# A graph layer that turns and multiplies one matrix twice: loads asked for on TensorE's progress, products in groups of four, a re-ordered front and end

## The chip, the core and the metric

The kernel runs on one core of one Trainium2 chip. Its engines are TensorE (PE, with its weight loads listed as PEld), VectorE (DVE), ScalarE (ACT), GpSimd (POOL) and SyncE (SP), which here only asks for transfers. The metric is the time of one execution in microseconds of device time; lower is better. Times are medians of runs; the rows below come from one profiled execution.

## The reference

`x` is 5120 x 64, `adj` is 5120 x 5120, all in fp32.

```python
u = par_u[0] * par_u[1] * (diag_u[:, None] * ego_u @ W_u) + ego_u    # first 2048 rows
i = par_i[0] * par_i[1] * (diag_i[:, None] * ego_i @ W_i) + ego_i    # other 3072 rows
e = concatenate([u, i])
h = adj @ (adj.T @ e)
out = (h - mean(h)) * rsqrt(var(h) + 1e-5) * ln_gamma + ln_beta + x   # over the 64 columns
x = layernorm(x + out)
```

## The kernel before

The matrix is read once, in 11 blocks of columns (b = 0 to 10): blocks 0 and 1 of 256 columns, the others of 512. A block comes in ten transfers, `loads` s = 0 to 9, of 512 rows each; a load of a wide block has 1 MB. Two halves of `ring` hold two wide blocks at a time, so that block b takes the place of block b - 2.

Each block is used twice. First `multiply(b, s)` (line 638) gathers `y = adj.T e` for the block's columns over its ten loads, eight matmuls a load. Then y is transposed on DVE (`turn_y`, line 499) and copied four times over into `y_rep` (`copy_y`, line 371, on ACT; for narrow blocks half of it on DVE, line 504). Second, `product(b, k)` (line 677) multiplies y into the block turned around: DVE turns the block by 32 x 32 squares (`turn`, line 489), a slot of 64 columns of half the rows at a time, and one slot feeds 16 matmuls. A narrow block has eight slots, a wide one sixteen; the first half of them (chunk 0) belongs to the first 2560 rows of h, the second (chunk 1) to the others. Four slots fit into `turned` (R = 4), so DVE can be four slots ahead of TensorE; the last slots go to a part of `ring` that is free by then.

The sums of a chunk stand in four PSUM banks. ACT moves them to `h_new` (`move_sums`, line 384) and POOL adds them to `h_sums` (line 313) before the next chunk may start in the same banks (`sums_left`).

The order on TensorE is written out by hand at the end of the program: `behind(b, ...)` names the loads that are multiplied there, `chunk(b, c)` the products. From block 2 on, one chunk of eight products stands between five loads of the next block. The queues are in order: whatever waits holds up everything behind it on its engine. SP asks for the loads in order; from block 3 on it waits, load by load, only until DVE has turned the chunk of block b - 2 that lies where the load goes (`t_ready`, line 272).

The front computes e in five batches of 1024 rows: x is transposed and multiplied by the weights (lines 614 and 623); DVE scales the result (462), adds x (467), sums each row (471) and scales the sum to a mean (473); POOL takes the mean off (288). Rows of e are centred, so that h needs no centring later. DVE then prepares two constants of the end (lines 512 and 513, `tail_ready`).

The end works on four groups of panels, `NORM`. For each: `turn_h` (691) turns h back and multiplies by gamma, ACT squares, `sum_squares` (699), a root on ACT, then on DVE the inverse (526), the scaling (544) and the addition of x (`add_c`; groups 0 and 1 on POOL, line 329); the second normalisation has a square, a row sum (554), a root, an inverse (558) and a scaling (`scale_z`; groups 0 to 2 on POOL, line 334). The last sums, chunk 1 of block 10, are added on DVE by four instructions (line 574), and groups 2 and 3 wait for all four.

## Time and profile before

| | |
|---|---|
| median of 3 runs | 411.73 us (411.66 to 416.04) |
| the profiled execution's own time | 414.31 us |
| its span, first to last instruction | 412.5 us |
| TensorE busy in it | 389.0 us |
| VectorE busy in it | 265.5 us |
| mean granted clock of TensorE | 0.973 |

The span is 1.81 us shorter than the profiled execution's time; what lies outside it is start and end of the program. Matmuls are pipelined and the records of each fp32 `matmul` are two weight loads and two matmuls, so that eight matmuls of a load show as x16, and a slot's 16 as x32.

### The profile page before, as it was taken

To read this page: it belongs to the slowest core of one execution; us is meant where nothing else is said; L and a number is where in the kernel's file an instruction comes from. 1 tells how busy PE (TensorE), PEld (TensorE's weight loads), DVE (VectorE), ACT (ScalarE), POOL (GpSimd) and SP (SyncE) were. 2 spreads that over 40 slices of the span, in tenths; PEclk is the share of its full clock that TensorE was granted. 3 is DMA by queue.
4 is the path that set the end of the run, shared out by engine and by line. 5 is a ranking of instruction groups with operands and counts; after the bars stand their busy time and mean duration, and the time that the engine had idled before them with its cause. 6 is when DMAs were issued, how large, how long until landed. Compare 5 with 4: busy or idle time off the path is not lost.

```text
span 412.5 us, 15127 instructions
## 1 busy us (share of the span) xinstructions
PE 389.0 (94%) x7046; PEld 260.3 (63%) x7046; DVE 265.5 (64%) x258; ACT 107.8 (26%) x267; POOL 92.3 (22%) x105
## 2 busy tenths in 40 slices
PE   7969999979999999999999999999999999999981
PEld 6856766555666656665666666556566656666771
DVE  2996750591376484948558493946749483999555
ACT  2112220701340161143016113401611340153232
POOL 0310030203058303204030411403041130303232
PEclk9998999998999999999999999999999999999975
DMA  8999999999267959795886979598697969000003
GB/s 251 348 349 362 385 386 386 386 384 387 104 224 289 310 207 378 246 388 195 327 305 214 377 244 387 174 349 287 229 331 252 390 227 336 2 4 5 2 27 102
DMA packets 61300, 108.63 MB, mean 263 GB/s; under 512 B 2219, under 2 KB 15148, under 8 KB 61238
## 3 DMA queue, kind: packets, MB, share of 16 engines
q1 hardware_dynamic: 60784, 107.49, 73.2%
q8 instruction: 55, 0.90, 0.9%
q10 hardware_dynamic: 454, 0.19, 0.2%
q14 instruction: 7, 0.06, 0.0%
HBM read 106.35 MB, written 1.31 MB: 261 GB/s over the span
## 4 chain that ended last, share of the span: by engine, by line
PE 82%; DVE 10%; issue 2%; ACT 2%; DMA 1%; POOL 0%; ACTq 0%; DVEq 0%
PE psum L638 40%; PE psum L677 39%; DVE turned L489 5%; ACT y_rep L371 2%; PE psum L691 2%; PE psum L699 1%; DMA ring<-in_weights_dram 1%; DVE e_all L467 1%; DVE stat L471 1%; DVE ring L462 1%; DVE stat L520 0%; DVE h_sums L574 0%; POOL h_sums L313 0%; DVE x_all L563 0%; DVE y_rep L554 0%
## 5 line engine op out<-in xcount | busy, mean ns | idle before, releaser
L489 DVE STREAM_TRANSPOSE turned<-ring 128x1280 f32<-128x1280 f32 x136 | 192.6, 1477 | 63.2 <-PE psum L677 63.1
L638 PE MATMUL psum<-ring,e_all 128*64 128x256 f32 (+1 forms) x1760 | 180.0, 363 | 1.4 <-POOL e_all L288 0.6
L677 PE MATMUL psum<-turned,y_rep 32*64 32x320 f32 x4352 | 160.3, 434 | 8.1 <-issue 4.7
L638 PEld LDWEIGHTS psum<-ring,e_all 128*64 128x64 f32 x1760 | 120.6, 138 | 61.7 <-issue 12.5
L677 PEld LDWEIGHTS psum<-turned,y_rep 32*64 32x64 f32 x4352 | 99.3, 133 | 65.2 <-issue 16.8
L313 POOL TENSOR_TENSOR h_sums<-h_new,h_sums 128x320 f32<-128x320 f32 x76 | 63.6, 870 | 280.6 <-ACT h_new L384 280.6
L371 ACT COPY y_rep<-y_own 32x256 f32<-32x256 f32 (+1 forms) x160 | 62.7, 392 | 94.8 <-DVE y_own L499 92.9
L384 ACT COPY h_new<-psum 128x320 f32<-128x320 f32 x76 | 30.5, 428 | 166.8 <-PE psum L677 146.7
L499 DVE STREAM_TRANSPOSE y_own<-psum 128x256 f32<-128x256 f32 (+1 forms) x11 | 4.6, 418 | 61.3 <-PE psum L638 61.3
L489 DVE STREAM_TRANSPOSE ring<-ring 128x1280 f32<-128x1280 f32 x24 | 33.7, 1473 | 0.3
L677 PE MATMUL psum<-ring,y_rep 32*64 32x320 f32 x768 | 26.6, 429 | 0.0
L677 PEld LDWEIGHTS psum<-ring,y_rep 32*64 32x64 f32 x768 | 16.8, 132 | 8.7 <-DVE ring L489 0.4
L288 POOL TENSOR_TENSOR e_all<-e_all,stat 128x512 f32<-128x512 f32 x5 | 5.2, 1043 | 18.2 <-DVE stat L473 18.2
L691 PE MATMUL psum<-gc,h_sums 128*128 128x128 f32 x40 | 6.6, 329 | 1.8 <-DVE h_sums L574 1.8
L691 PEld LDWEIGHTS psum<-gc,h_sums 128*128 128x128 f32 x40 | 5.9, 232 | 2.9 <-DVE h_sums L574 2.4
L699 PEld LDWEIGHTS psum<-ones,turned 128*128 128x128 f32 x40 | 6.8, 262 | 0.5 <-issue 0.5
L623 PE MATMUL psum<-ring 128*128 128x128 f32 x40 | 5.5, 280 | 1.5 <-DMA ring<-in_weights_dram 1.5
L699 PE MATMUL psum<-ones,turned 128*128 128x2 f32 x40 | 6.7, 295 | 0.0
L297 POOL TENSOR_TENSOR x_all<-x_all,vec_sb 128x512 f32<-128x512 f32 x5 | 6.2, 1283 | 0.0
L334 POOL TENSOR_TENSOR x_all<-x_all,y_rep 128x768 f32<-128x768 f32 (+1 forms) x3 | 4.0, 1329 | 9.7 <-DVE y_rep L558 9.7
L623 PEld LDWEIGHTS psum<-ring 128*128 128x128 f32 x40 | 4.9, 191 | 1.9 <-DMA ring<-in_weights_dram 1.7
L378 ACT COPY h_sums<-psum 128x320 f32<-128x320 f32 x8 | 2.8, 440 | 11.0 <-PE psum L677 11.0
(52 smaller groups left out, 77.4 us busy)
## 6 DMA issues: line engine op xcount, KB each, us to landing
ring<-in_adj_dram SPq DMA_DIRECT2D x90, 1024.0 KB, 11.3
ring<-in_adj_dram SPq DMA_DIRECT2D x20, 512.0 KB, 9.2
x_all<-in_x_dram SPq DMA_DIRECT2D x5, 256.0 KB, 6.1
out_dram<-x_all SPq DMA_DIRECT2D x2, 384.0 KB, 2.5
out_dram<-x_all SPq DMA_DIRECT2D x2, 256.0 KB, 2.4
ring<-in_constants_dram ACTq DMA_DIRECT2D x1, 96.0 KB, 3.2
ring<-in_weights_dram ACTq DMA_DIRECT2D x2, 32.0 KB, 4.4
ring<-in_diags_dram ACTq DMA_DIRECT2D x1, 20.0 KB
```

Of the source, the lines that this page charges most:

```text
L288: nc.gpsimd.tensor_tensor(e_k, e_k, on_rows(e_sum[k % 2]), ALU.add).then_inc(e_ready, 1)
L297: nc.gpsimd.tensor_tensor(by_panel(x_batch(k)), by_panel(x_batch(k)), on_panels(beta_sb, BATCH), ALU.add).then_inc(x2_ready, 1)
L313: nc.gpsimd.tensor_tensor(to, h_new[n % 2][:, :].rearrange("p (t i) -> p t i", i=Q), to, ALU.add).then_inc(h_added, 1)
L371: last = nc.scalar.copy(y_to(b, c, dh, g), y_of(b, c, dh))
L384: nc.scalar.copy(h_new[n % 2][:, :].rearrange("p (t i) -> p t i", i=Q), sums_in(b, chunk, g)).then_inc(h_moved, 1)
L489: nc.vector.transpose(slot(n).rearrange("p (m t i) -> p t m i", i=Q, m=GA), of.rearrange("p t (m j) -> p t m j", j=Q)).then_inc(t_ready, 1)
L499: nc.vector.transpose(y_own[:, 0:WIDTH[b] // 2], y_ps(b)[:, 0:WIDTH[b] // 2]).then_inc(y_turned, 1)
L623: mm = pe.matmul(xw_ps[k % 2][:, j * P:(j + 1) * P], xt_sb[k % 2][:, j * P:(j + 1) * P], w2[:, g * P:(g + 1) * P], start=True, stop=True)
L638: mm = pe.matmul(y_ps(b)[D * c:D * (c + 1), 0:cols], e_all[:, t * D:(t + 1) * D], panels(b)[:, t, cols * c:cols * (c + 1)], start=(t == 0) ...
L677: mm = pe.matmul(h_ps(b, chunk)[g][D * h:D * (h + 1), 0:PW], y_rep[b % 2][rows, m * D:(m + 1) * D], by_half[rows, i, h], start=(m == 0), s ...
L691: mm = pe.matmul(g_ps(k)[:, i * P:(i + 1) * P], h_sums[:, at:at + P], gc2[:, :], start=True, stop=True)
L699: mm = pe.matmul(ss_ps(k)[:, 2 * i:2 * i + 2], sq_all[:, at:at + P], ones2[:, :], start=True, stop=True)
```

## The change

It does these things:

- **Loads.** From block 5 on SP waits before most loads for a mark of TensorE's progress, beside the old wait: for `a_used`, which counts the loads that TensorE has begun to multiply (from block 4 on), or for `t_used`, the count of slots used. Loads 1, 2, 3 of block b are asked for as loads 5, 7, 9 of block b - 1 begin; load 4 after the third slot of chunk 1 of block b - 2; loads 6, 7, 8 as loads 0, 2, 4 of the same block b begin; load 9 after the third slot of chunk 0 of block b - 1. Loads 0 and 5 have the old wait alone.
- **Order.** In blocks 0 to 2 products come in groups of two or four with one to five loads between them, not in chunks of eight. At the end the products of blocks 9 and 10 alternate (`LATE`), and chunk 1 of both is summed in the same banks, so that the sums of block 9's chunk 1 are not moved. The slots get their numbers from `number(b, k)`.
- **y of block 2** is copied half by DVE; ACT copies its first half before it moves the sums of block 1's chunk 1.
- **Front.** The weights and x are centred beforehand (`mean_x` and three steps on the weights on DVE; x less its mean on POOL, line 331 after), so that e needs only the scaling and one addition (`add_e`). One of the two transfers of weights goes through SP. `make_tail` stands among block 1's turns.
- **End.** `add_c` of groups 0 and 1 goes from POOL to DVE, the second normalisation of both stands ahead of the last additions on DVE, these are eight instructions in two parts, each group waits for its own part, and four matmuls whose result nobody reads stand after the last product.

```diff
+    LATE = [(PREV, 8, 12), (LAST, 0, 8), (PREV, 12, 16), (LAST, 8, 16)]
...
+                    if b >= 5:
+
+                        if s in (1, 2, 3):
+                            sp.wait_ge(a_used, NS * (b - 5) + 2 * s + 4)
+                        elif s == 4:
+                            sp.wait_ge(t_used, FIRST[b - 2] + 11)
+                        elif s in (6, 7, 8):
+                            sp.wait_ge(a_used, NS * (b - 4) + 2 * s - 11)
+                        elif s == 9:
+                            sp.wait_ge(t_used, FIRST[b - 1] + 3)
...
-            for b in range(1, NB):
+            move_sums(1, 0)
+
+            copy_y(2, 0)
+            move_sums(1, 1)
+            copy_y(2, 1)
+            for b in range(2, NB):
                 move_sums(b, 0)
-                if b + 1 < NB:
+                if b < LAST:
                     copy_y(b + 1)
+                if b < PREV:
                     move_sums(b, 1)
...
+            def mean_x(k):
+
+                dve.wait_ge(x_in[k], 16)
+                if k >= 2:
+                    dve.wait_ge(x_centred, k - 1)
+                nc.vector.tensor_reduce(x_sum[k % 2], by_panel(x_batch(k)), AXIS.X, ALU.add).then_inc(x_summed, 1)
+                dve.wait_ge(x_summed, k + 1)
+                nc.vector.tensor_scalar(x_sum[k % 2], x_sum[k % 2], -1.0 / D, None, ALU.mult).then_inc(x_meant, 1)
...
+            def add_e(k):
                 dve.wait_ge(xw_ready, k + 1)
+                if k >= 2:
+                    dve.wait_ge(e_ready, k - 1)
                 nc.vector.tensor_tensor(by_panel(e_tmp[k % 2]), by_panel(xw_ps[k % 2][:, :]),
                                         on_rows(row_scale[:, k * BATCH:(k + 1) * BATCH]), ALU.mult).then_inc(e_scaled, 1)
                 dve.wait_ge(e_scaled, k + 1)
-                dve.wait_ge(x_in[k], 16)
+                dve.wait_ge(x_centred, k + 1)
                 e_k = e_all[:, k * BATCH * D:(k + 1) * BATCH * D]
-                nc.vector.tensor_tensor(e_k, e_tmp[k % 2], x_batch(k), ALU.add).then_inc(e_added, 1)
-                dve.wait_ge(e_added, k + 1)
-                if k >= 2:
-                    dve.wait_ge(e_ready, k - 1)
-                nc.vector.tensor_reduce(e_sum[k % 2], by_panel(e_k), AXIS.X, ALU.add).then_inc(e_reduced, 1)
-                dve.wait_ge(e_reduced, k + 1)
-                nc.vector.tensor_scalar(e_sum[k % 2], e_sum[k % 2], -1.0 / D, None, ALU.mult).then_inc(e_summed, 1)
+                nc.vector.tensor_tensor(e_k, e_tmp[k % 2], e_k, ALU.add).then_inc(e_ready, 1)
+
...
-
-
-            dve.wait_ge(t_used, FIRST[NB])
-            dve.wait_ge(h_added, 8 * LAST - 8)
-            for g in range(4):
-                last = nc.vector.tensor_tensor(sums_of(1, g), sums_in(LAST, 1, g), sums_of(1, g), ALU.add)
-            last.then_inc(h_last, 1)
-
+            add_c(1)
             reduce_z(0)
             invert_z(0)
             reduce_z(1)
+            invert_z(1)
+
+
+            dve.wait_ge(t_used, FIRST[NB])
+            dve.wait_ge(h_added, moved(PREV - 1, 1) + 4)
+            for k in range(2, 4):
+                t, n = NORM[k]
+                at = slice((t - PA) // 2, (t - PA + n) // 2)
+                for g in range(4):
+                    to = sums_of(1, g)[:, at]
+                    last = nc.vector.tensor_tensor(to, sums_in(LAST, 1, g)[:, at], to, ALU.add)
+                last.then_inc(h_last, 1)
...
+                    if b >= 4 and t == SUP * s:
+
+                        mm.then_inc(a_used, 1)
...
-                                           by_half[rows, i, h], start=(m == 0), stop=(m == WIDTH[b] // Q - 1))
+                                           by_half[rows, i, h], start=(m == 0 and (b, chunk) != (LAST, 1)),
+                                           stop=(m == WIDTH[b] // Q - 1 and (b, chunk) != (PREV, 1)))
...
             turn_x(0)
+            spread_vec()
+            turn_diag()
             turn_x(1)
-            pe.wait_ge(w_in, 32)
+            pe.wait_ge(w_ready, 2)
             pe.wait_ge(w_zeroed, 1)
             embed(0)
-            spread_vec()
-            turn_diag()
+            embed(1)
             turn_x(2)
...
+            behind(0, 4, 5, 6, 7, 8, 9)
+
+
+            behind(1, 0)
+            product(0, 0, 4)
+            behind(1, 1, 2, 3)
+            product(0, 4, 8)
+            behind(1, 4, 5, 6, 7, 8, 9)
+            behind(2, 0)
+            product(1, 0, 4)
+            behind(2, 1, 2, 3, 4, 5)
+            product(1, 4, 6)
+            behind(2, 6, 7, 8, 9)
+            product(1, 6, 8)
+            behind(3, 0)
+            product(2, 0, 4)
+            behind(3, 1, 2, 3)
+            product(2, 4, 8)
+            behind(3, 4, 5, 6)
+            product(2, 8, 12)
+            behind(3, 7, 8, 9)
+            product(2, 12, 16)
+            behind(4, 0, 1, 2, 3, 4)
+            for b in range(3, LAST):
+                product(b, 0, 8)
+                behind(b + 1, 5, 6, 7, 8, 9)
+                if b < PREV:
+                    product(b, 8, 16)
                     behind(b + 2, 0, 1, 2, 3, 4)
 
+            product(PREV, 8, 12)
+            product(LAST, 0, 8)
+            product(PREV, 12, 16)
+            product(LAST, 8, 10)
+            turn_h(0)
+            sum_squares(0)
+            product(LAST, 10, 11)
+            turn_h(1)
+            sum_squares(1)
+            product(LAST, 11, 16)
+
+
+            pe.wait_ge(sd_ready, 2)
+            for i in range(4):
+                mm = pe.matmul(spare_ps, e_all[:, 0:P], e_all[:, P:2 * P], start=True, stop=True)
+            mm.then_inc(warmed, 1)
             for k in range(2, 4):
                 turn_h(k)
                 sum_squares(k)
```

TensorE's order, blocks 1 and 2, before (y_rep1 is the copied y of block 1, y_rep0 that of block 2; line 677 is `product`, 638 `multiply`):

```order
L638 MATMUL psum<-ring,e_all 64x256 x64
L677 MATMUL psum<-turned,y_rep1 64x320 x64
L638 MATMUL psum<-ring,e_all 64x256 x16
L677 MATMUL psum<-turned,y_rep0 64x320 x128
L638 MATMUL psum<-ring,e_all 64x256 x64
```

And after (lines 774 and 729 are the same two):

```order
L729 MATMUL psum<-ring,e_all 64x256 x40
L774 MATMUL psum<-turned,y_rep1 64x320 x32
L729 MATMUL psum<-ring,e_all 64x256 x32
L774 MATMUL psum<-turned,y_rep1 64x320 x32
L729 MATMUL psum<-ring,e_all 64x256 x8
L774 MATMUL psum<-turned,y_rep0 64x320 x64
L729 MATMUL psum<-ring,e_all 64x256 x24
```

Block 2's first eight products stood in a row behind two loads of block 3; now they are two groups of four, the first behind one load of block 3, with three loads between them.

SP's queue from the middle of block 2 on, with what each row waits for, before (the row with 80 is all of blocks 3 to 10):

```order
L273 DMA ring<-in_adj_dram 128x4x256 x17
L273 DMA ring<-in_adj_dram 128x4x512 x8
L273 DMA ring<-in_adj_dram 128x4x512 [waits tail_ready,e_ready] x2
L273 DMA ring<-in_adj_dram 128x4x512 [waits t_ready] x80
L279 DMA out_dram<-x_all 128x2x256 [waits out_ready0]
```

And after:

```order
L316 DMA ring<-in_adj_dram 128x4x512 x8
L316 DMA ring<-in_adj_dram 128x4x512 [waits tail_ready,e_ready] x2
L316 DMA ring<-in_adj_dram 128x4x512 [waits t_ready] x21
L316 DMA ring<-in_adj_dram 128x4x512 [waits a_used,t_ready] x3
L316 DMA ring<-in_adj_dram 128x4x512 [waits t_used,t_ready]
```

Blocks 3 and 4 and load 0 of block 5 keep the one wait; from then on eight of ten loads have a second one.

DVE's queue after the last turn, before (574 is the addition of the last sums, 554 and 558 belong to the second normalisation):

```order
L526 RECIPROCAL y_rep1<-y_rep1 128x8
L544 TENSOR_TENSOR turned<-psum,y_rep1 128x512
L526 RECIPROCAL y_rep1<-y_rep1 128x12
L544 TENSOR_TENSOR turned<-psum,y_rep1 128x768
L574 TENSOR_TENSOR h_sums<-psum,h_sums 128x10x32 x4
L554 TENSOR_REDUCE y_rep1<-turned 128x8
```

And after (603, 629, 635, 639 and 643 are the old 526, 544, 550, 554 and 558):

```order
L603 RECIPROCAL y_rep1<-y_rep1 128x8
L629 TENSOR_TENSOR turned<-psum,y_rep1 128x512
L635 TENSOR_TENSOR x_all<-turned,x_all 128x512
L603 RECIPROCAL y_rep1<-y_rep1 128x12
L629 TENSOR_TENSOR turned<-psum,y_rep1 128x768
L635 TENSOR_TENSOR x_all<-turned,x_all 128x768
L639 TENSOR_REDUCE y_rep1<-turned 128x8
L643 RECIPROCAL y_rep1<-y_rep1 128x8
L639 TENSOR_REDUCE y_rep1<-turned 128x12
L643 RECIPROCAL y_rep1<-y_rep1 128x12
L669 TENSOR_TENSOR h_sums<-psum,h_sums 128x6x32 x4
L669 TENSOR_TENSOR h_sums<-psum,h_sums 128x4x32 x4
```

Six more instructions now stand ahead of the last additions, and the additions are in two parts of 192 and 128 columns.

## Rows read from the trace of the kernel before

**Rows 1.** The page: busy times, granted clock by fortieths, instruction queue, and loads.

```profile
PE 389.0 (94%) x7046; PEld 260.3 (63%) x7046; DVE 265.5 (64%) x258; ACT 107.8 (26%) x267; POOL 92.3 (22%) x105
...
PEclk9998999998999999999999999999999999999975
...
q8 instruction: 55, 0.90, 0.9%
...
ring<-in_adj_dram SPq DMA_DIRECT2D x90, 1024.0 KB, 11.3
```

**Rows 2.** Timeline of TensorE: start, duration, instructions [idle before <- releaser].

```profile
117.59 8.85 PE L638 MATMUL psum<-ring,e_all 128*64 128x256 f32 x80
...
163.04 8.87 PE L677 MATMUL psum<-turned,y_rep 32*64 32x320 f32 x256
...
253.91 9.32 PE L677 MATMUL psum<-turned,y_rep 32*64 32x320 f32 x256
...
271.94 5.64 PE L677 MATMUL psum<-turned,y_rep 32*64 32x320 f32 x160
278.34 3.49 PE L677 MATMUL psum<-turned,y_rep 32*64 32x320 f32 x96 [0.76 <-issue]
...
326.16 6.17 PE L677 MATMUL psum<-turned,y_rep 32*64 32x320 f32 x174
332.98 3.44 PE L677 MATMUL psum<-turned,y_rep 32*64 32x320 f32 x82 [0.66 <-issue]
```

**Rows 3.** Four stretches: length, busy time (instructions) by engine, clock, DMA share, GB/s.

```profile
242.78:278.33 35.55, 34.73 (x638) 21.90 (x638) 22.52 (x19) 9.65 (x24) 7.71 (x9) 1.00 0.83 297
127.00:132.00 5.00, 5.00 (x156) 3.31 (x145) 4.19 (x3) 0.00 (x0) 5.00 (x5) 1.00 0.92 337
363.00:385.00 22.00, 22.00 (x664) 14.63 (x656) 21.86 (x17) 10.40 (x26) 6.70 (x8) 1.00 0.02 4
386.60:394.00 7.40, 7.34 (x129) 5.42 (x127) 2.08 (x4) 1.17 (x3) 2.03 (x2) 1.00 0.01 2
```

**Rows 4.** Timeline of VectorE, the front.

```profile
8.90 0.30 DVE L447 COPY vec_sb<-psum 128x132 f32<-128x132 f32 x1 [6.95 <-PE psum L607]
...
20.72 1.04 DVE L467 TENSOR_TENSOR e_all<-ring,x_all 128x512 f32<-128x512 f32 x1
21.80 0.69 DVE L471 TENSOR_REDUCE stat<-e_all 128x8 f32<-128x512 f32 x1
...
22.60 0.25 DVE L512 TENSOR_SCALAR gc<-ring,gamma_col 64x64 f32<-64x64 f32 x1
...
23.90 5.69 DVE L489 STREAM_TRANSPOSE turned<-ring 128x1280 f32<-128x1280 f32 x4
```

**Rows 5.** Timeline of TensorE, the first product, and blocks 2 and 3.

```profile
31.09 6.26 PE L677 MATMUL psum<-turned,y_rep 32*64 32x320 f32 x128 [2.89 <-ACT y_rep L371]
...
79.76 0.77 PE L677 MATMUL psum<-turned,y_rep 32*64 32x320 f32 x8
...
85.93 4.67 PE L677 MATMUL psum<-turned,y_rep 32*64 32x320 f32 x127 [0.30 <-issue]
92.49 0.92 PE L677 MATMUL psum<-turned,y_rep 32*64 32x320 f32 x6 [1.90 <-issue]
93.34 15.52 PE L638 MATMUL psum<-ring,e_all 128*64 128x256 f32 x128
```

**Rows 6.** Timeline of ScalarE around block 2's y.

```profile
72.26 6.63 ACT L371 COPY y_rep<-y_own 32x256 f32<-32x256 f32 x16 [11.73 <-DVE y_own L499]
```

**Rows 7.** Timeline of all engines, the end.

```profile
385.52 2.50 PE L691 MATMUL psum<-gc,h_sums 128*128 128x128 f32 x20
...
394.05 1.68 DVE L574 TENSOR_TENSOR h_sums<-psum,h_sums 128x320 f32<-128x320 f32 x4 [0.88 <-PE psum L677]
...
395.78 2.07 PE L691 MATMUL psum<-gc,h_sums 128*128 128x128 f32 x12 [1.84 <-DVE h_sums L574]
...
401.91 1.71 PE L699 MATMUL psum<-ones,turned 128*128 128x2 f32 x8
```

More of the change, by code:

```diff
@@ L213, in landed, with number @@
                 engine.wait_ge(a_in[HALF[b]][s], 16 * ((b - 1) // 2 + 1))
-        def slot(n):
-            if n >= FREE:
-                at = HALF[PREV] * NT * W + (n - FREE) % RSLOTS * SLOT
+        def number(b, k):
+            if b < PREV or k < SA[PREV] and b == PREV:
+                return FIRST[b] + k
+            n = FREE
+            for of, k0, k1 in LATE:
+                if of == b and k0 <= k < k1:
+                    return n + k - k0
+                n += k1 - k0
+        def slot(n):
+            late = n - FREE
+            if 0 <= late < 8 or 12 <= late < 16:
+                at = HALF[PREV] * NT * W + late % 12 * SLOT
+                return ring[:, at:at + SLOT]
+            if late >= 16:
+                at = HALF[LAST] * NT * W + (late - 16) * SLOT
                 return ring[:, at:at + SLOT]
@@ L232, in sums_of, with moved @@
             return h_sums[:, 4 * PW * chunk:4 * PW * (chunk + 1)].rearrange("p (t g i) -> p g t i", g=4, i=Q)[:, g]
+        def moved(b, chunk):
+            return 8 * (b - 1) + 4 * chunk if b < LAST else 8 * (PREV - 1) + 4
         def sums_in(b, chunk, g):
@@ L344, in _ @@
             act.dma_start(const_sb, constants).then_inc(const_in, 16)
-            for h in range(2):
-                act.dma_start(w2[h * D:(h + 1) * D, :].rearrange("p (g c) -> p g c", g=2)[:, :, h * D:(h + 1) * D],
-                              weights.rearrange("(g d) c -> d g c", g=2)).then_inc(w_in, 16)
+            load_w(act, 0)
             act.dma_start(vec_row, vectors).then_inc(vec_in, 16)
@@ L366, in copy_y @@
                     act.wait_ge(t_used, FIRST[b - 1])
-                for c in range(2):
-                    for dh in range(1 if b < 2 else 2):
+                for c in halves or range(2):
+                    for dh in range(1 if b < 3 else 2):
                         for g in range(4):
@@ L379, in move_sums @@
                     else:
-                        n = 8 * (b - 1) + 4 * chunk + g
+                        n = moved(b, chunk) + g
                         if n >= 2:
@@ L649, in sums_left, with product, multiply_slot @@
                 elif b == LAST:
-                    if chunk == 1:
-                        pe.wait_ge(h_moved, 8 * (b - 2) + 4 + g + 1)
+                    pass
                 elif b >= 1:
                     pe.wait_ge(h_moved, 8 * (b - 1) + 4 * chunk - 4 + g + 1)
-            def product(b, k):
-                n = FIRST[b] + k
+            def product(b, k0, k1):
+                for k in range(k0, k1):
+                    multiply_slot(b, k)
+            def multiply_slot(b, k):
+                n = number(b, k)
                 chunk, i0 = k // SA[b], GA * (k % SA[b])
@@ L704, in behind @@
                     multiply(b, s)
-            def chunk(b, c):
-                for k in range(SA[b] * c, SA[b] * (c + 1)):
-                    product(b, k)
-                    if b == LAST and c == 1 and k == SA[b] + 4:
-                        turn_h(0)
-                        turn_h(1)
-                    if b == LAST and c == 1 and k == SA[b] + 5:
-                        sum_squares(0)
-                        sum_squares(1)
             pe.wait_ge(zeros_made, 1)
```

193 lines of the change are left out of this document (108 added, 85 removed).

## The prediction, made before the changed kernel was run

> **What bounds the kernel now.** TensorE does. I read the page first [rows 1]: it is busy for 389.0 of 412.5 us, no other engine for two thirds of that. So the question is how long it works for the least it could, and where the rest lies. The least comes from two undisturbed rows [rows 2]: five loads are multiplied in 8.85 us (1.77 each; the next row starts a little before its last matmul ends, so about 1.76), and a chunk of eight products takes 8.87 us (1.10 a slot). Each stretch of TensorE's timeline is held against these.
>
> Four places stand out. **The front**: the first product starts at 31.09 us, after 2.89 us of waiting for y [rows 5]. What made y late was VectorE, which had the rounds for e until 22.60, the constants of the end until 23.90, and then four turns of 5.69 us in all ahead of y [rows 4]. **Block 2**: its first eight products stand between 79.76 and 93.34, 13.6 us for 8.9 [rows 5]. ACT copies y without a pause from 72.26 to 78.89 [rows 6] and only then moves the sums that have to leave the banks; after that TensorE waits 1.90 us at 92.49. The eight loads behind take 15.52 us where 8 x 1.77 is 14.2. **The steady part**: most chunks take 8.87, some 9.32, and five take 9.9 to 10.3; the rows show the fourth and the last of the five (271.94 to 281.83, and 326.16 to 336.42) [rows 2]. In these stands an idle piece whose releaser is "issue": nothing that the profile knows ended it. **The end**: the last product ends at 394.05, and 18.45 us follow [rows 7].
>
> What "issue" is, the counts tell. From the one such piece to the next TensorE goes through 638 matmuls and 638 weight loads [rows 3], 1276 instructions, and with a few bare waits that is 5 x 256. The instruction queue moved 55 packets for 14,092 such records [rows 1], 256 each. So the idle stands where a packet of 256 instructions runs out and the next is not there. Products use one up in 4.4 us (half a chunk). In the fourth of the five chunks the idle comes after 160 records, so the packet before it ran out after 32, 1.1 us into the chunk; in the last after 174, at 1.6 us. In all five both borders lie in one chunk, which makes the 4.4 us the whole time to fetch. With loads landing at 337 GB/s (127 to 132 us) that was not enough; from 363 to 385, with 4 GB/s, five packets were used up at full pace and TensorE was busy for all 22.00 us [rows 3]. At 85.93 to 92.49, in the first, densest loads, a packet took 4.67 + 1.90 = 6.6 us [rows 5].
>
> **The change part by part.** The sum is made against the profiled execution: 414.31 us, of which 412.5 are span. That execution lies 2.6 us above the median of 411.73; the terms are differences and are taken from either.
>
> *Front, -2.7 us.* A round for e costs 0.70 + 1.08 + 0.80 us from start to start (the addition at 20.72, the sum at 21.80, the next thing at 22.60) [rows 4]. The means of x and their scaling stay (0.80 a batch), but the first, and the few small steps on the weights, go into the 6.95 us in which VectorE waits for the first matmuls. That is -0.8. The constants (1.30 us) go among block 1's turns, where VectorE waits for TensorE: -1.3. One transfer of weights leaves ACT's queue, so that the two transfers behind it, on which the row scales wait, are asked for one place earlier: I take -0.6, between 0 and one issue. TensorE's queue now has the diagonals' transposes ahead of the second batch, so embedding starts later than before; VectorE has its own first steps by then, so I count nothing. Range -1.5 to -3.4. TensorE still idles before the first product and the clock, which fell in that slice [rows 1], probably falls again; its cost stays.
>
> *Blocks 0 to 2, -2.6 us.* Recovered: 13.6 - 8.9 = 4.7, and 15.52 - 14.2 = 1.4 us, in all 6.1. VectorE takes half of y's copies and ACT moves the sums between the two halves of the rest; with four products between loads, VectorE's four turns of advance are enough. What comes instead: the sums of block 1 still have to be moved (four copies behind the last products of block 1, with one load of 1.8 us as cover), 0.6. One more load than before is multiplied after the first product, 0.9. And the packets: with groups of four slots a border still falls behind a border after 4.9 to 5.8 us in five or six places, by the counts, while a fetch took up to 6.6 us in this traffic. I take 3.0 in all less 1.0 that was lost that way before: 2.0. So -6.1 + 0.6 + 0.9 + 2.0 = -2.6; the packets alone make the range -4.6 (no wait) to +1 (6.6 us or more each time).
>
> *Steady part, -3.8 us.* The five long chunks lose 5.7 us together (1.0 in the fourth, 1.4 in the last, the others between), of which 0.45 is what other chunks lose too (9.32 against 8.87) and stays. The change does nothing to the packets; it lets fewer loads stand in front of them. Bounds: all 5.3 go, as in the stretch without loads, or none. With loads asked for 3.5 us apart (two loads' work) and 1 MB flowing in some 3.1 us at the 337 GB/s of the loaded stretch [rows 3], there is about one at a time. I take -3.8, nearer to the stretch without loads: block 4's loads are not spaced, which leaves about 1.0, and a border in the first half microsecond of a chunk still meets a fresh load, 0.5.
> What is queued behind the new waits is SP's own list alone: later loads, at last the four stores. Who waits for a late load is `multiply` and the turns; the tightest is load 9, asked for after the third slot, so 5.5 us of products and four loads (7.1) before its use: 12.6 us. Issue to landing was 11.3 us in the median, with several in a row [rows 1]; a lone one must be faster. Cost: none.
>
> *End, -3.2 us.* The first part of the last additions has 192 of 320 columns: 1.0 for 1.68 us [rows 7], -0.7. TensorE's 20 matmuls behind it ran from 395.78 to 403.62, 7.84 us, mostly at the half clock (1.2 GHz) of the last two fortieths [rows 1]; ten took 2.50 at 385.52, so 5.0 at full clock (2.4 GHz): -2.8. Whether the clock holds: it fell after pauses of 1.84, 1.90 and 2.89 us [rows 5, 7]; the four spare matmuls take about 1.0 (0.25 each), so that the pause is some 0.2. Against it, `invert_z(2)` ahead of `reduce_z(3)` makes the last sum wait for a root, +0.3. VectorE's new work ahead of the additions: between its last turn and 394.0 it was busy for 2.08 of 7.40 us and POOL for 2.03 with the additions of x [rows 3]; those and two sums (0.8, 1.2) and inverses (0.9) make 6.9. It fits, by half a microsecond. Range -3.6 to +0.5. The order of the last chunks moves no work; the sums no longer moved were hidden.
>
> Sum: -2.7 - 2.6 - 3.8 - 3.2 = -12.3. From the profiled execution 402.0, from the median **399.4 us**.
>
> **The rivals.** *The packets wait as before.* For: loads still flow most of the time, and if a packet waits for whatever is ahead, one load may be enough. Then the steady term is 0: 403.2 us. The Trainium skill ("DMA: Bandwidth & Descriptors", Queues, rings and completion order) says that each DMA engine takes turns between its queues, packet by packet; by that rule a fetch never stands behind a load, spacing loads changes nothing, and the time would be this rival's 403.2. The trace speaks against it: with loads flowing five borders were missed, without them none of five [rows 3].
>
> *The clock falls at the end and the front stays late.* The row of the clock shows both falls today. Without the end's 2.8 and with 1.2 less in the front: 403.4 us; together with the first rival 407.2.
>
> *No packet waits left.* If lone groups of four hide the fetches (3.0 less) and the clock does not fall in the front (the first group of four at 31.09 takes 6.26 us for 4.4 [rows 5], 1.8 less): 394.6 us.
>
> *Loads come too late: slower.* Loads now wait for TensorE and TensorE for loads. Place: load 9, and load 4 likewise after a third slot, twice a block for six blocks. Each microsecond of landing beyond 12.6 us then costs TensorE a microsecond at 12 places. The other terms give 8.5 us, so it decides from 0.7 us beyond, 13.3 us; at 14.1 the time is 411.73 - 8.5 + 18 = 421 us. Against it, 11.3 is the median with many in flight.
>
> **How the numbers follow.** Forecast 399.4, chance 0.45, from 396.5 to 402.5 by its unknown costs; packets as before (403.2) 0.18; clock and front (403.4) 0.14; both (407.2) 0.04; no packet waits (394.6) 0.15; late loads (421) 0.04. The range 394.0 to 405.0 leaves out the last, the pair, and the tails. One per cent, 4.1 us, is about what a measurement of this kernel can tell from no change: faster by more than that (under 407.6) holds all but the slow case and a part of the pair and of mishaps: 0.90; same 0.06; slower 0.04.
>
> **What would show it.** The first product starts near 28.4 us; block 2's products come in fours with no pause of 1.9; the chunk at block 3's start is about 5 us earlier. In the steady part the five chunks of 9.9 to 10.3 become 8.9 or 9.3, but for one or two, and the fortieths of GB/s even out near 300. The last product ends near 385, its 20 following matmuls take 5 us, and the clock's last fortieths are at full. It is wrong if pauses "issue" of half a microsecond and more stay in the steady part, if a pause there ends with a load's landing, if the clock is at its half behind the last product, or if DVE's additions start visibly after it.

## The result, and the profile after

The changed kernel takes **399.41 us** in the median of four runs (398.82 to 399.52), the kernel before beside it 412.36 (411.66 to 416.04): a ratio of 0.967, 95% interval 0.961 to 0.973. Its profiled span is 397.6 us, 14.9 less than that of before; the profiled execution of before lay 2 us above its median.

The page, after: clock and transfer rate by fortieths, and the loads [rows 1].

```profile
PEclk9999999999999999999999999999999999999995
...
GB/s 232 350 348 355 385 387 385 386 386 386 380 379 73 346 247 320 302 277 316 287 325 234 358 275 299 283 279 329 277 304 275 340 266 304 108 3 3 3 68 66
...
ring<-in_adj_dram SPq DMA_DIRECT2D x90, 1024.0 KB, 7.3
```

The loads land 7.3 us after their issue in the median, for 11.3 before. The timeline of TensorE, after (729 is `multiply`, 774 `product`, 791 `turn_h`, 799 `sum_squares`; [rows 2, 5, 7] are the same places before):

```profile
28.15 4.57 PE L774 MATMUL psum<-turned,y_rep 32*64 32x320 f32 x128 [1.13 <-ACT y_rep L405]
...
43.05 5.60 PE L729 MATMUL psum<-ring,e_all 128*64 128x128 f32 x82 [0.66 <-issue]
...
75.48 5.53 PE L774 MATMUL psum<-turned,y_rep 32*64 32x320 f32 x128
80.94 5.40 PE L729 MATMUL psum<-ring,e_all 128*64 128x256 f32 x48
86.27 4.56 PE L774 MATMUL psum<-turned,y_rep 32*64 32x320 f32 x128
90.76 5.40 PE L729 MATMUL psum<-ring,e_all 128*64 128x256 f32 x48
...
119.19 8.87 PE L774 MATMUL psum<-turned,y_rep 32*64 32x320 f32 x256
...
172.39 9.31 PE L774 MATMUL psum<-turned,y_rep 32*64 32x320 f32 x256
...
226.03 8.87 PE L774 MATMUL psum<-turned,y_rep 32*64 32x320 f32 x256
...
261.65 5.64 PE L774 MATMUL psum<-turned,y_rep 32*64 32x320 f32 x160
267.56 3.49 PE L774 MATMUL psum<-turned,y_rep 32*64 32x320 f32 x96 [0.27 <-DVE turned L562]
...
315.38 9.40 PE L774 MATMUL psum<-turned,y_rep 32*64 32x320 f32 x256
...
351.08 9.23 PE L774 MATMUL psum<-ring,y_rep 32*64 32x320 f32 x256
...
376.92 5.64 PE L774 MATMUL psum<-ring,y_rep 32*64 32x320 f32 x160
383.96 1.58 PE L791 MATMUL psum<-gc,h_sums 128*128 128x128 f32 x12 [0.32 <-DVE h_sums L669]
...
387.61 0.95 PE L799 MATMUL psum<-ones,turned 128*128 128x2 f32 x8
```

Read against the rows of before, start by start. The first product: 31.09 to 28.15, **-2.9** (forecast -2.7). From there to block 3's first chunk: 126.37 - 31.09 = 95.28 before, 119.19 - 28.15 = 91.04 now, **-4.2** (-2.6). From there to the last row of products: 236.35 before, 351.08 - 119.19 = 231.89 now, **-4.5** (-3.8). From there to the end of the span: 49.78 before, 46.52 now, **-3.3** (-3.2). The five long chunks, now at 119.19, 172.39, 226.03, 261.65 and 315.38, take 8.87 to 9.40. The one at 261.65 still has a pause, of 0.27 us, which the profile puts to VectorE's turns. The first group of products takes 4.57 and not 6.26; the 20 matmuls behind the last product take 4.6 us, from 383.96 to 388.56. The half clock of the last fortieth lies behind TensorE's last matmul.

### The profile page after: what moved, and what is told of

Its sections match the earlier page's. It is cut to its first block, busy times and chain, and to the rows that moved or that the text cites. A ratio compares the mean times of both kernels' runs of the same rounds, so it can differ in the third digit from the quotient of the medians.

```text
span 397.6 us, 15194 instructions
## 1 busy us (share of the span) xinstructions
PE 383.9 (97%) x7054; PEld 254.8 (64%) x7054; DVE 268.7 (68%) x277; ACT 103.5 (26%) x255; POOL 85.9 (22%) x99
## 4 chain that ended last, share of the span: by engine, by line
PE 79%; DVE 15%; issue 2%; ACT 2%; POOL 0%; DVEq 0%
PE psum L729 40%; PE psum L774 33%; DVE turned L562 10%; DVE ring L562 3%; PE psum L715 2%; ACT y_rep L405 1%; PE psum L791 1%; PE psum L809 1%; PE psum L799 1%; PE psum L705 1%; DVE stat L597 1%; POOL h_sums L356 0%; DVE turned L629 0%; DVE x_all L635 0%; DVE y_rep L639 0%
## 5 line engine op out<-in xcount | busy, mean ns | idle before, releaser
L562 DVE STREAM_TRANSPOSE turned<-ring 128x1280 f32<-128x1280 f32 x140 | 198.4, 1477 | 70.9 <-PE psum L774 70.9
L729 PEld LDWEIGHTS psum<-ring,e_all 128*64 128x64 f32 x1760 | 119.3, 137 | 62.3 <-issue 12.3
L356 POOL TENSOR_TENSOR h_sums<-h_new,h_sums 128x320 f32<-128x320 f32 x72 | 60.3, 872 | 274.0 <-ACT h_new L418 274.0
L405 ACT COPY y_rep<-y_own 32x256 f32<-32x256 f32 (+1 forms) x152 | 59.5, 391 | 92.2 <-DVE y_own L572 90.4
L418 ACT COPY h_new<-psum 128x320 f32<-128x320 f32 x72 | 29.0, 428 | 156.9 <-PE psum L774 138.0
L562 DVE STREAM_TRANSPOSE ring<-ring 128x1280 f32<-128x1280 f32 x20 | 28.1, 1470 | 0.1
L774 PE MATMUL psum<-ring,y_rep 32*64 32x320 f32 x640 | 22.8, 430 | 0.1
L774 PEld LDWEIGHTS psum<-ring,y_rep 32*64 32x64 f32 x640 | 14.0, 132 | 7.4 <-ACT y_rep L405 0.7
L331 POOL TENSOR_TENSOR e_all<-x_all,stat 128x512 f32<-128x512 f32 x5 | 5.2, 1043 | 12.5 <-DVE stat L493 12.4
L580 DVE COPY y_rep<-y_own 32x128 f32<-32x128 f32 (+1 forms) x24 | 5.8, 242 | 0.4
L394 ACT COPY ring<-psum 128x512 f32<-128x512 f32 x5 | 2.9, 587 | 9.7 <-PE psum L705 9.7
```

The source lines that it names most:

```text
L331: nc.gpsimd.tensor_tensor(e_k, by_panel(x_batch(k)), on_rows(x_sum[k % 2]), ALU.add).then_inc(x_centred, 1)
L356: nc.gpsimd.tensor_tensor(to, h_new[n % 2][:, :].rearrange("p (t i) -> p t i", i=Q), to, ALU.add).then_inc(h_added, 1)
L405: last = nc.scalar.copy(y_to(b, c, dh, g), y_of(b, c, dh))
L418: nc.scalar.copy(h_new[n % 2][:, :].rearrange("p (t i) -> p t i", i=Q), sums_in(b, chunk, g)).then_inc(h_moved, 1)
L562: nc.vector.transpose(slot(n).rearrange("p (m t i) -> p t m i", i=Q, m=GA), of.rearrange("p t (m j) -> p t m j", j=Q)).then_inc(t_ready, 1)
L580: last = nc.vector.tensor_copy(y_to(b, c, 1, g), y_of(b, c, 1))
```

## The experiments

Differences are taken from the changed kernel run once more beside the first three experiments. The others ran on two other chips with only the kernel before beside them (413.22 and 412.15 us there, 411.91 here), so that a part of their differences can be the chip's.

> The changed kernel once more, unaltered, as the measure for the runs beside it. Both theories: 399.4 us within 0.5 us; the first product again near 28.2 us and no half clock before it.

399.58 us (398.52 to 399.74), ratio 0.968 (0.965 to 0.971). The kernel before ran from 409.15 to 414.67 beside it: a scatter of 5.5 us against 1.2. The mean granted clock of its 17 runs goes with the times, if not strictly: 0.984 or 0.985 in the five fastest, 0.973 to 0.977 in the four slowest.

**Without the pacing.**

```diff
-                    if b >= 5:
-                        if s in (1, 2, 3):
-                            sp.wait_ge(a_used, NS * (b - 5) + 2 * s + 4)
...
-                        elif s == 9:
-                            sp.wait_ge(t_used, FIRST[b - 1] + 3)
```

> The changed kernel without the new waits of the loads from block 5 on; all else, TensorE's instructions included, is the same. Theory (a packet of instructions is late behind loads in flight): chunks of 9.9 to 10.3 us return from block 5 on, the four that stood at 180.63, 235.18, 271.94 and 326.16 before; each loses about 1.0, so 3.5 to 4.5 us more than the changed kernel, 403 to 404 us. Rival (spacing the loads does nothing for the packets, the gain of the steady part comes from elsewhere, as from the work taken off ACT and POOL): no change, 399.4 us.

402.68 us (401.32 to 403.63), ratio 0.976 (0.973 to 0.979): 3.1 more, a little under the 3.5 to 4.5 expected. Its loads land after 12.4 us in the median. TensorE's timeline in it (764 is `product`):

```profile
119.14 8.87 PE L764 MATMUL psum<-turned,y_rep 32*64 32x320 f32 x256
...
172.53 6.68 PE L764 MATMUL psum<-turned,y_rep 32*64 32x320 f32 x181
179.54 2.94 PE L764 MATMUL psum<-turned,y_rep 32*64 32x320 f32 x75 [0.33 <-issue]
...
227.04 7.21 PE L764 MATMUL psum<-turned,y_rep 32*64 32x320 f32 x194
234.65 2.41 PE L764 MATMUL psum<-turned,y_rep 32*64 32x320 f32 x62 [0.40 <-issue]
...
318.40 6.16 PE L764 MATMUL psum<-turned,y_rep 32*64 32x320 f32 x173
325.29 3.44 PE L764 MATMUL psum<-turned,y_rep 32*64 32x320 f32 x83 [0.72 <-issue]
```

The three shown, and the one at 263.81, lose 0.5 to 1.2 us each against the changed kernel, with the pauses at the records where they were before (181, 194, 173 here; the fourth after 160); three other chunks lose 0.2 to 0.4. The fifth long chunk of before, block 3's first, is not back: 8.87 at 119.14, without any pacing.

**The pacing alone**, in the kernel before: the ten lines above and the mark `a_used` in `multiply`, nothing else.

> The kernel before, with nothing but the new waits of the loads from block 5 on and the mark of TensorE's progress that they need. Theory: the four long chunks from block 5 on shrink to 8.9 to 9.3 us, the first of the five (block 3) stays; 3.5 to 4 us less than the kernel before, about 408 us. Rival: 412 us, no change.

408.81 us (406.22 to 414.97), ratio 0.992 (0.988 to 0.996): 3.1 less than before, between 1.6 and 4.8 by the interval. Rows of TensorE's timeline in it, behind block 2's first products and at the end (649 `multiply`, 705 `turn_h`, 713 `sum_squares`):

```profile
93.39 14.03 PE L649 MATMUL psum<-ring,e_all 128*64 128x256 f32 x128
...
391.03 1.60 PE L705 MATMUL psum<-gc,h_sums 128*128 128x128 f32 x12 [1.85 <-DVE h_sums L585]
...
394.70 0.95 PE L713 MATMUL psum<-ones,turned 128*128 128x2 f32 x8
```

The chunks that stood at 180.63 and 235.18 shrink as expected (9.31 at 179.04, 8.87 at 232.68); those that stood at 271.94 and 326.16 keep 9.59 and 9.45. What I had not expected is in these rows. The pauses ahead of them are those of before, 1.90 and 1.85 us, yet here the clock did not fall: 14.03 us for the eight loads and not 15.52 [rows 5], 4.6 for the 20 matmuls and not 7.84 [rows 7]. So a pause of the same length costs 1.5 or 3.2 us in one execution and nothing in another, and the profile of before had caught both.

**No spare matmuls** (the wait and the four matmuls ahead of `turn_h(2)` left out).

> The changed kernel without the four matmuls behind the last product whose result nobody reads, and without their wait. TensorE then pauses for about 1.5 us before the next group. Theory: the clock falls to its half there and the 20 matmuls take 7.5 to 8 us for 4.6; the time grows by 2 to 3 us, to 402 us. Rival: the additions in two parts have already made the pause short enough for the clock to stay; then 399.4 us or a little less.

399.72 us (398.85 to 400.92), ratio 0.969 (0.966 to 0.972): the rival. The pause is now 1.40 us and the clock holds in the profile. It held in the others too, as far as their means tell: the granted clock is 0.990 or 0.991 in all six runs, 0.989 to 0.993 in the changed kernel's five:

```profile
384.38 1.58 PE L791 MATMUL psum<-gc,h_sums 128*128 128x128 f32 x12 [1.40 <-DVE h_sums L669]
```

**The last additions in one part**, no spare matmuls.

```diff
-            for k in range(2, 4):
...
-                last.then_inc(h_last, 1)
+            for g in range(4):
+                to = sums_of(1, g)
+                last = nc.vector.tensor_tensor(to, sums_in(LAST, 1, g), to, ALU.add)
+            last.then_inc(h_last, 2)
```

> The changed kernel with the last additions in one part of four instructions again, and without the spare matmuls: TensorE pauses for some 2 us behind the last product. Theory: 0.7 us more for the larger additions and, in a part of the executions, up to 3 us more where the clock falls in that pause: a median of 400.2 to 403 us, with the scatter of 2 us and more that the kernel before has. Rival: the clock does not fall behind a pause of 2 us there: 400.2 us and a scatter of half a microsecond.

402.89 us (400.15 to 404.73), ratio 0.974 (0.970 to 0.978): 3.2 more than with two parts, and the scatter is back. In the profiled execution the clock fell (788 is `turn_h`, 1.58 us where it holds):

```profile
385.30 2.70 PE L788 MATMUL psum<-gc,h_sums 128*128 128x128 f32 x12 [1.94 <-DVE h_sums L666]
```

The two lowest times are 0.4 and 0.7 above the kernel with two parts, as the additions' own price says; the other four are 2 to 4.6 us above these. The mean granted clock of the runs sorts them the same way: 0.991 and 0.989 in the two, 0.979 to 0.981 in the four.

**The constants first again**: `make_tail()` ahead of block 0's turns.

> The changed kernel with the two constants of the end made ahead of block 0's turns again, as before, so that VectorE turns y later. Theory: the first product starts later by the 0.5 to 1.3 us that the constants take there, and the whole time grows by as much: 399.9 to 400.9 us, with the clock staying at full in front of the first product as long as the pause stays under the 2.5 us at which it fell in the kernels before. Rival: the pause, then near 2 us, is enough for the clock to fall, and the first group of four takes 6.2 for 4.6 us: 401.5 to 402.5 us. A third: the last load of block 0 sets the start, then nothing is lost, 399.5 us.

399.74 us (399.28 to 400.16), ratio 0.968 (0.965 to 0.971): the time of the third, nothing is lost. TensorE in it (728 `multiply`, 773 `product`; the first row is block 0's last load):

```profile
25.17 1.09 PE L728 MATMUL psum<-ring,e_all 128*64 128x128 f32 x16 [0.40 <-DMA ring<-in_adj_dram]
...
27.94 4.57 PE L773 MATMUL psum<-turned,y_rep 32*64 32x320 f32 x128 [0.17 <-ACT y_rep L405]
```

TensorE waits load by load for block 0. Its last load is multiplied until 26.26, VectorE's four turns, the constants ahead of them (0.56 us here), last until 26.28, and y is turned from 26.32 on: the two end together. In the changed kernel's first profile the turns end last (26.64, the load 25.53), in its second the load (26.23, the turns 26.15). So the constants fill room that the loads leave, and which of the two sets the start changes from one execution to the next.

**The old order of blocks 0 to 2** in the changed kernel.

```diff
...
-            behind(2, 1, 2, 3, 4, 5)
-            product(1, 4, 6)
-            behind(2, 6, 7, 8, 9)
-            product(1, 6, 8)
-            behind(3, 0)
-            product(2, 0, 4)
...
+            behind(2, 2, 3, 4, 5, 6, 7, 8, 9)
+            product(1, 4, 8)
+            behind(3, 0, 1)
+            product(2, 0, 8)
+            behind(3, 2, 3, 4, 5, 6, 7, 8, 9)
+            product(2, 8, 16)
```

> The changed kernel with the products of blocks 0 to 2 in the old order (block 2 in chunks of eight); front, y's copies, pacing and end stay changed. Theory: block 2's first eight products again take 10 to 11 us and meet late packets, block 3's first chunk is long again by 1.0; 2 to 4 us more than the changed kernel, 401.5 to 403.5 us, and a wider scatter if a pause of 1.9 us returns. Rival: the new copies of y, not the order, made the gain of these blocks: 399.5 us.

404.04 us (401.84 to 404.89), ratio 0.978 (0.975 to 0.981): 4.5 more, for 2 to 4 expected. TensorE's timeline in it:

```profile
89.60 0.76 PE L774 MATMUL psum<-turned,y_rep 32*64 32x320 f32 x6 [1.63 <-issue]
...
121.83 6.15 PE L774 MATMUL psum<-turned,y_rep 32*64 32x320 f32 x168
128.29 3.46 PE L774 MATMUL psum<-turned,y_rep 32*64 32x320 f32 x88 [0.31 <-issue]
```

The pause in block 2 returns, and block 3's first chunk is long (9.92) in spite of the pacing. In this profile the clock held behind the pause, and the mean of its run is 0.990; it is 0.984 and 0.985 in the two slowest of the six runs, so that a part of the 4.5 can be the clock.

**The new front alone**, in the kernel before.

> The kernel before with the new front alone: centred weights and x, the new order of TensorE's front, the second transfer of weights on SP, the constants among block 1's turns. Old order of blocks 0 to 2, no pacing, old end. Theory: the first product starts near 28.2 to 29 us and its first group of four takes 4.6 and not 6.2 us since the pause ahead of it is short: 3 to 4.5 us less than the kernel before, and a scatter of several microseconds that stays, from the pauses in block 2 and at the end. Rival: what the front gains is given back where the packets of blocks 0 to 2 come late, 0 to 1.5 us less.

411.02 us (407.40 to 414.76), ratio 0.996 (0.993 to 1.000): 1.1 less, between 0.2 and 3.0 by the interval. The time is the rival's, yet the timeline did what the theory said (718 `product`, 732 `turn_h`):

```profile
28.69 4.56 PE L718 MATMUL psum<-turned,y_rep 32*64 32x320 f32 x128
...
89.69 0.76 PE L718 MATMUL psum<-turned,y_rep 32*64 32x320 f32 x6 [1.62 <-issue]
...
391.19 2.32 PE L732 MATMUL psum<-gc,h_sums 128*128 128x128 f32 x12 [1.84 <-DVE h_sums L615]
```

Block 3 starts 3.0 us earlier than in the kernel with pacing alone, whose front is the old one (121.93 for 124.93), but the clock fell at the end of this execution. Nothing is given back in the steady part of it: from block 3's first chunk to the last row of products 236.19 us (121.93 to 358.12), 236.35 before. So the rival's reason isn't seen. The lowest times lie 2.0 apart (407.40, and 409.41 before); why the medians lie only 1.1 apart stays open in a scatter of 7 us, in which the mean clock runs from 0.972 to 0.988.

**The borders shifted.** 88 instructions ahead of the first product, without the pacing.

```diff
+            for i in range(176):
+                pe.wait_ge(const_in, 16)
             product(0, 0, 4)
```

> The changed kernel without the pacing, and with 88 instructions more on TensorE ahead of the first product (bare waits on what is long there), so that every border of 256 instructions falls 1.5 us earlier in a chunk. Theory (the pauses belong to the borders): the long chunks move to others, to those whose first border now lies 1.2 to 2.0 us into the chunk: chunk 1 of block 3, chunk 0 of block 5, chunk 1 of block 7, chunk 0 of block 9; chunk 1 of block 4, chunk 0 of blocks 6 and 7 and chunk 1 of block 8, which were long without the pacing, become 8.9 to 9.3 us. Rival (they belong to what goes on in a block): the same chunks stay long. The whole time is 1 to 4 us more, for the bare waits.

One run, 414.53 us. That is 11.9 above the kernel without pacing and not 1 to 4: the waits hold TensorE for 8.66 us and the clock falls there, so only the places count (764 `product`; the chunks are block 3's second, block 5's first, block 6's first, block 7's second, block 9's first):

```profile
147.53 6.16 PE L764 MATMUL psum<-turned,y_rep 32*64 32x320 f32 x171
154.43 3.45 PE L764 MATMUL psum<-turned,y_rep 32*64 32x320 f32 x85 [0.74 <-issue]
...
202.20 6.69 PE L764 MATMUL psum<-turned,y_rep 32*64 32x320 f32 x184
209.45 2.92 PE L764 MATMUL psum<-turned,y_rep 32*64 32x320 f32 x72 [0.56 <-issue]
...
245.41 4.01 PE L764 MATMUL psum<-turned,y_rep 32*64 32x320 f32 x106 [0.69 <-issue]
...
300.04 3.48 PE L764 MATMUL psum<-turned,y_rep 32*64 32x320 f32 x93 [0.15 <-issue]
...
354.87 2.95 PE L764 MATMUL psum<-turned,y_rep 32*64 32x320 f32 x80 [1.01 <-issue]
```

All four chunks that were named are long (9.77 to 10.35 us; the lowest, block 7's second, has a pause of only 0.15), and of the four named to shrink three did (8.87 to 9.31). Block 6's first stayed long, against the expectation, with its pause now after 150 records and not 194, where its second border has moved to: 44 matmuls earlier, which with their 44 weight loads are the 88 instructions. The pauses belong to the borders.

**Two loads asked for later still.**

```diff
-                            sp.wait_ge(t_used, FIRST[b - 2] + 11)
+                            sp.wait_ge(t_used, FIRST[b - 2] + 11 + 5)
...
-                            sp.wait_ge(t_used, FIRST[b - 1] + 3)
+                            sp.wait_ge(t_used, FIRST[b - 1] + 3 + 5)
```

> The changed kernel with loads 4 and 9 of blocks 5 to 10 asked for five slots (5.5 us) later still, so that 7.1 us are left of the 12.6. The loads landed 5.4 to 8.1 us after their issue in the changed kernel. Theory of the late loads: the four that took over 7.1 cost what is above it, and the queue behind them shifts: 400 to 403 us. Rival: there is more slack than 12.6 us, nothing changes: 399.6 us. If both of the twelve places lost several microseconds, above 410 us.

408.09 us (406.60 to 408.72), ratio 0.990 (0.985 to 0.994): 8.5 more, and by neither theory. Hardly any time goes to landings: the rows of five loads take 8.85 to 9.08 us in the steady part. The loads behind the late one are asked for in a bunch, in the queue's order: none between 170.29 and 181.37 us, then three within 1.3. The packets of instructions are late as never before; the page's row of loads and two chunks of TensorE's timeline:

```profile
ring<-in_adj_dram SPq DMA_DIRECT2D x90, 1024.0 KB, 10.2
...
189.97 8.29 PE L774 MATMUL psum<-turned,y_rep 32*64 32x320 f32 x228
198.71 1.32 PE L774 MATMUL psum<-turned,y_rep 32*64 32x320 f32 x28 [0.45 <-issue]
...
339.35 7.78 PE L774 MATMUL psum<-turned,y_rep 32*64 32x320 f32 x220
348.06 1.83 PE L774 MATMUL psum<-turned,y_rep 32*64 32x320 f32 x36 [0.93 <-issue]
```

Marks that come this late cost 5.4 us more than no marks at all. The bunch can't be the whole reason: without any marks five loads are asked for within 3.6 us (180.49 to 184.08), a denser bunch, and that kernel is faster. Why the same borders come later here no run shows.

**The means one turn earlier.** In the changed kernel the second chunks of blocks 3 to 7 still take 9.31 or 9.32. Its timeline in the first of them, of VectorE and of TensorE's weight loads (597 and 599 are the mean, 562 the turns):

```profile
139.65 0.64 DVE L597 TENSOR_REDUCE stat<-x_all 128x8 f32<-128x512 f32 x1
140.33 0.17 DVE L599 TENSOR_SCALAR stat<-stat 128x8 f32<-128x8 f32 x1
140.41 7.08 DVE L562 STREAM_TRANSPOSE turned<-ring 128x1280 f32<-128x1280 f32 x5
143.36 0.78 PEld L774 LDWEIGHTS psum<-turned,y_rep 32*64 32x64 f32 x32 [0.43 <-DVE turned L562]
```

The mean stands between turns that TensorE is about to need.

```diff
-                    if 3 <= b < 3 + NBATCH and k == SA[b] + 4:
+                    if 3 <= b < 3 + NBATCH and k == SA[b] + 3:
                         mean_c(b - 3)
```

> The changed kernel with VectorE's means for the end (a sum and a scaling, 0.8 us, in blocks 3 to 7) one turn earlier: behind the fourth turn of chunk 1, where VectorE waits for TensorE, and no longer between the fifth and the sixth. Theory: the chunks of 9.32 us become 8.87, five times 0.45: 2.2 us less than the changed kernel, 397.3 us. Rival: in these chunks the wait for a turn only hides a late packet, and 0.3 to 0.5 a chunk stays: 398.5 to 399.5 us.

**397.39 us** (396.66 to 397.65), ratio 0.962 (0.959 to 0.965): 2.2 less than the changed kernel, as worked out, and better than both kernels. The second chunks of blocks 3 to 7 take 8.87, all five; the first of them:

```profile
136.07 8.87 PE L774 MATMUL psum<-turned,y_rep 32*64 32x320 f32 x256
```

**Fewer loads in flight early**, with the means moved.

```diff
+                    if 1 <= b <= 4:
+                        i = NS * b + s - (2 if b >= 2 else 4)
+                        landed(sp, i // NS, i % NS)
                     sp.dma_start(panels(b)[:, SUP * s:SUP * (s + 1)],
```

> The kernel with the means moved (397.4 us), and in blocks 1 to 4 a limit on the loads in flight: SP asks for a wide load only when the load two before has landed (a narrow one: four before). Theory (a packet waits behind what is in flight): the waits for packets in blocks 0 to 2, 0.5 + 0.7 + 1.0 us, mostly go: 395.2 to 396.5 us. Rival: two in flight keep the transfers below their rate where these blocks need it, and TensorE waits for loads instead: 398 to 401 us.

403.25 us (401.35 to 405.14), ratio 0.977 (0.974 to 0.981): the rival, and beyond its 398 to 401 us; 5.9 more than without the limit. TensorE's timeline in it (732 `multiply`, 777 `product`):

```profile
35.45 4.56 PE L777 MATMUL psum<-turned,y_rep 32*64 32x320 f32 x128
39.94 5.46 PE L732 MATMUL psum<-ring,e_all 128*64 128x128 f32 x96
...
73.81 1.95 PE L732 MATMUL psum<-ring,e_all 128*64 128x256 f32 x16 [2.08 <-DMA ring<-in_adj_dram]
```

The packets are in time here (4.56, and no pause near 43), but the rate falls from some 385 to between 280 and 371 GB/s in the fortieths of these blocks, and TensorE waits for loads instead. Early, the loads are the scarcer thing.

## Why the prediction was right, and where its sizes were not

**The whole.** 399.4 was forecast and 399.4 came, but the agreement is better than the terms. Every term came out as large or larger between the two profiles, 14.9 in all for 12.3; the difference is what the profiled execution of before held above its median, mostly half clock behind two pauses, which the pacing-alone kernel shows as absent in another execution, behind pauses of the same length at the same places. One at a time the parts measure 3.1 (pacing, taken out or alone), 4.5 (order), 1.1 (front) and 3.2 us (additions in one part, no spare matmuls), 11.9 together; they are measured in different kernels, and all but the pacing taken out hold an unknown share of half clock. That the forecast was met to a tenth is luck: the terms for the clock were read from a profile in which it fell at three places, and taken off a median in which it falls in a part of the runs; terms that were too small elsewhere made up for it.

**Front, -2.7.** The start came 2.9 earlier. Between the two profiles VectorE begins block 0's turns 2.9 us earlier (20.96 for 23.90 [rows 4]), much as summed, but the items don't add: the constants were counted at -1.3, and put back they cost 0.2 us, within the scatter, since block 0's last load comes about as late as VectorE. What the other two items give no run separates. The step "the clock probably falls again" was wrong: behind the pause of 1.13 us it held, and the first group took 4.57 for 6.26.

**Blocks 0 to 2, -2.6.** Right in kind, too small. Between the profiles it is 4.2. Packets cost 1.2 us (0.66 at 43.05, 0.5 in the group at 35.41) where I took 3.0. The sums of block 1 cost 1.0, the 5.53 at 75.48 against 4.56, for 0.6. Of the 1.0 that I counted as lost to packets before, the trace of before shows 0.3 outside block 2 (a pause of 0.32 us at 45.95). The clock gave 1.7 more. Against that, changing between loads and products has a price that I left out: three loads and four products take 5.33 + 4.49 = 9.82 us (80.94 to 90.76) where the rates of long rows give 9.68, and there are some five such pairs more, 0.7. With these sizes the sum is -6.1 + 1.0 + 0.9 + 1.2 - 0.3 - 1.7 + 0.7 = -4.3. (The range was also added up wrongly: with no wait at all, its own terms give -5.6 and not -4.6.) And block 3's first chunk belongs here: it is short without the pacing and long with the old order, so the late packet there went with the order. In the changed kernel the loads run dry at that point (73 GB/s in the thirteenth fortieth); that this is why is argued, not tested.

**Steady part, -3.8.** The mechanism is right, shown from both sides (3.1 each way) and by the shifted borders. The term was 0.7 too large as a term of the pacing: of the 4.5 between the profiles, 1.06 is block 3's chunk. "Block 4's loads leave 1.0" was wrong for that reason; "0.5 stays" holds twice, in the chunks of 9.40 at 261.65 and 315.38. The first of these varies: its pause is 0.27 to 0.92 us in the kernels with pacing, 0.92 in the one without spare matmuls.

The kept traces show the packets themselves, on queue q8, 55 of 16 KB in every execution. The 14 profiles show 63 pauses of TensorE (0.15 us and more) that are put to "issue" or to VectorE's turns. In 62 of them a packet begins to move 2.3 to 2.7 us before TensorE goes on and is in place 1.2 to 1.6 us before it; the other is the pause of 8.66 us that the inserted waits make. So the pauses marked <-DVE turned are packets too. The transfer itself is hardly slower among loads: from 120 to 340 us its median is 1.02 us with pacing, 1.09 without, and it takes 0.9 to 1.4 where no loads flow. What varies is how long after a border it begins: by the counts some 2.9 us in the chunk at 326.16 of before, 2.1 in the same chunk at 315.38 now (an estimate from records at 0.034 us each). What holds it back until then, the loads' queue or something else that they keep busy, no run shows.

The Trainium skill ("DMA: Bandwidth & Descriptors", Queues, rings and completion order) says that an engine takes turns between its queues by packets. The prediction drew from it, as a rival, that spacing loads changes nothing. That is refuted: spaced they took 3.1 us less, asked for too late 8.5 more. Whether the engines take turns these runs do not show. The Trainium skill also says ("Runtime: NRT & Kernel Launch", Instruction fetch mechanics) that instructions come in blocks of 256 and that crossing into the next is mostly hidden. The 256 agrees with the shifted run. Hidden the crossing mostly is where loads come one at a time (one pause of 0.27 us in the changed kernel's steady part), and not where they come in bunches (0.32 to 0.76 us at five borders there before).

**End, -3.2.** The size is right, its cause was not. The step that gave the spare matmuls 2.8 us fails: without them nothing is lost. The additions in two parts do it, since they bring the pause to 1.40 us, from 1.84 before and 1.94 in one part here; behind 1.40 the clock held in the profile, and, to judge by the mean clocks, in the other five runs. Whether spare matmuls would hold the clock with the additions in one part wasn't run. That gain is also no constant: in some executions of before it wasn't there to be had. VectorE's work ahead of the additions fitted: they start at 382.66, 0.1 us behind the last product. (Its parts add up to 7.0 and not 6.9 in the prediction, and 394.05 is where the additions of before begin; the last product's row ends at 393.94.)

**Late loads.** The rival didn't occur, and its rule was wrong: with 5.5 us less slack the kernel lost 8.5 us, and hardly any of it to waits for loads. The danger of late marks is late packets, not late data.

## What to carry to other kernels

Where an unrolled engine idles for no releaser, count its instructions from pause to pause; a constant number points at instruction fetch, and the packets of the instruction queue in the trace can confirm it. Here evenly spaced loads helped (3.1 us), loads spaced too late hurt more than none spaced, and a limit on loads in the stage that lives from their rate cost more than the packets there.

Where equal runs scatter by some per cent and matmuls stand behind pauses near 2 us, compare the runs' mean granted clocks: here they went with the times, and a profile of such a kernel is one draw. Shortening the pause at the end by half a microsecond, from 1.94 to 1.40, removed that scatter.

Side work on an engine that feeds another belongs where that engine waits, even one instruction away.

## What the runs showed of the hardware

TensorE's clock fell to its lower level (1.2 of 2.4 GHz) behind pauses of 1.84 (twice), 1.90 and 1.94 us in some profiles and stayed at full behind 1.85, 1.90 and 2.08 in others; behind 1.13, 1.40, 1.62 and 1.63 it stayed, behind 2.52, 2.89 and 8.66 it fell. Bare waits that are long fulfilled are not free: 88 such instructions in a row put off the first product by 7.9 us (36.06, and 28.14 in the kernel without pacing), 0.09 us each; no packet of instructions begins to move between 26.14 and 40.16 us. In the 62 pauses that end with a packet of instructions, TensorE goes on 2.3 to 2.7 us after the packet begins to move.
